# Natural channel runs in a block-diagonal operand 80 columns wide, and a token list from rounded 32-bit one-hot matrices

### Which function is being tuned?

```python
# attention: 16 heads of 16 channels, 31 causal taps, B = 4, T = 2048, C = 256
w = softmax(einsum('btc,fc->btf', x, w_lin).reshape(B, T, H, K), -1)
we[b, h, t, s] = w[b, t, h, s - t + 30]   # 0 outside 0 <= s - t + 30 < 31
out = einsum('bhts,bhsr->bhtr', we, x.reshape(B, T, H, R))

# feed-forward: 8192 tokens, 16 experts, top 2, and a shared expert of 704
rw, sel = top_k(softmax(x @ gate_w.T), 2)          # rw normalised
expert_out[n] = sum over the 2 chosen e of rw * down_e(silu(gate_e(x)) * up_e(x))
out = expert_out + sigmoid(x @ shared_gate_w.T) * shared(x)

x = x + layernorm(attention(layernorm(x)))
x = x + layernorm(feed_forward(layernorm(x)))
```

### What was edited?

In the attention, a slot of `xbd` is now stored with the channels in their natural order, 16 next to each other for each of the four heads, instead of with the four heads interleaved; the ones go into a fifth slot of the same size, of which 4 of the 16 columns are used. The moving operand of a product is thus 80 columns wide instead of 68, and is read in runs of 16 elements instead of one element in four. The separate input `xp` is gone and `x` is read in both places; the buffer `zero` is 4 columns wide, and part of `av` takes its place as the source of the zero padding.

In the token list, `in_blk` and `in_row` are rounded 32-bit (`F32R`) instead of bf16. With bf16 the token number had to be sent as two parts, so `in_blk` had two one-hot matrices (2 x 144 columns). Now one instruction writes the token number less 4096 into 144 columns, and one addition makes `ids`. The larger `in_row` reaches into the place of expert 14, whose copy therefore waits until the lists are taken.

```diff
 SLOT_C = C // HS
-MW = SLOT_C + HS
+MW = SLOT_C + HC
 CB = 8
...
 
-    x_blk = xp.rearrange("(h u) (b j) c -> h (u b) j c", h=HALVES, j=J)
+    x_blk = x.rearrange("(h u) (b j) c -> h (u b) j c", h=HALVES, j=J)
     x_nat = x.rearrange("a (n p) c -> (a n) p c", p=P)
...
         probs = sb("probs", [P, NB, NG, J])
-        xbd = sb("xbd", [P, 2, CB + 1, MW, NG])
+        xbd = sb("xbd", [P, 2, CB + 1, HS + 1, NG, HC])
         am = sb("am", [P, 2, NG, CB, 2, J])
...
         graw, draw = raw
-        zero = sb("zero", [P, C])
+        zero = sb("zero", [P, 4])
         names = """ve_passed sp_passed w_in0 w_in1 w_hi w_lo zeros consts ident_ok places_ok gw_in padded
...
                 for k in range(HS):
-                    sp.dma_start(xbd[32 * k:32 * k + 32, q, :, HC * k:HC * k + HC, :].rearrange("p b r g -> p b (r g)"),
+                    sp.dma_start(xbd[32 * k:32 * k + 32, q, :, k].rearrange("p b g r -> p b (g r)"),
                                  xn_rows[bass.ds(start, CB + 1), :, k * SLOT_C:(k + 1) * SLOT_C].rearrange("b j c -> j b c")
...
                     sp.dma_start(gws[:], gw).then_inc(s["gw_in"], 16)
-                    sp.wait_ge(s["zeros"], 1)
+                    sp.wait_ge(s["zeros"], 2)
                     for a in range(BATCH):
-                        sp.dma_start(xn_d[a, 0], zero[0:J, 0:C]).then_inc(s["padded"], 16)
+                        sp.dma_start(xn_d[a, 0], av[0:J, 0, 0]).then_inc(s["padded"], 16)
 
...
         def _(po):
+            nc.gpsimd.memset(av[0:J, 0, 0], 0.0).then_inc(s["zeros"], 1)
             nc.gpsimd.memset(zero[:], 0.0).then_inc(s["zeros"], 1)
...
             nc.gpsimd.memset(ident[:], 0.0).then_inc(s["consts"], 1)
-            po.wait_ge(s["zeros"], 1)
+            po.wait_ge(s["zeros"], 2)
             po.wait_ge(s["consts"], 3)
...
                     po.wait_ge(s["norm_ok"], i + 4)
-                    nc.gpsimd.memset(xbd[part, :, :, SLOT_C + k:SLOT_C + k + 1, :], 1.0).then_inc(s["places_ok"], 1)
+                    nc.gpsimd.memset(xbd[part, :, :, HS, :, k:k + 1].rearrange("p q b g r -> p (q b) g r"), 1.0).then_inc(s["places_ok"], 1)
                     nc.gpsimd.affine_select(out=mask[part, 0], in_=mask[part, 0], compare_op=ALU.is_ge, fill=0.0, base=-2,
...
                     nc.vector.reciprocal(rs[:, t].rearrange("p (k g) -> p g k", g=NG),
-                                         pv[:, :, SLOT_C:MW]).then_inc(s["rs_ok"], 1)
+                                         pv[:, :, SLOT_C:SLOT_C + HS]).then_inc(s["rs_ok"], 1)
                     ve.wait_ge(s["rs_ok"], m + 1)
...
                             ins = nc.tensor.matmul(pso[q][t][J * b:J * b + J, g * MW:(g + 1) * MW],
-                                                   am[:, q, g, e, side], xbd[:, q, e + side, :, g],
+                                                   am[:, q, g, e, side], xbd[:, q, e + side, :, g, :],
                                                    start=(g == 0 and side == 0), stop=(g == NG - 1 and side == 1),
...
         col = sb("col", [P, NBK], BF16)
-        ids_f = sb("ids_f", [P, NBK])
-        own_i = sb("own_i", [P, 2], I32)
-        own = sb("own", [P, 2])
+        col_f = sb("col_f", [P, NBK])
+        own_i = sb("own_i", [P, NT], I32)
+        own = sb("own", [P, NT])
         gap = sb("gap", [P, NT])
...
         rest = parts.put("rest", [P, LATE, E], F32, half_h + 10240)
-        in_row = parts.put("in_row", [P, 2 * GROUP, P], BF16, 15 * 3 * C * 4)
-        in_blk = parts.put("in_blk", [P, 2 * GROUP, 2, NBK], BF16, (E + 13) * 3 * C * 4)
+        in_row = parts.put("in_row", [P, 2 * GROUP, P], F32R, 14 * 3 * C * 4)
+        in_blk = parts.put("in_blk", [P, 2 * GROUP, NBK], F32R, (E + 13) * 3 * C * 4)
         names = """e_in0 e_in1 e_hi iota_ok below_ok gap_ok exp_ok both_ok sums_ok cs_ok bcol_ok turn_ok
...
             nc.gpsimd.iota(col_i[:], pattern=[[1, NBK]], base=0, channel_multiplier=0).then_inc(s["iota_ok"], 1)
-            nc.gpsimd.iota(own_i[:], pattern=[[0, 2]], base=0, channel_multiplier=1).then_inc(s["iota_ok"], 1)
+            nc.gpsimd.iota(own_i[:], pattern=[[P, NT]], base=-T // 2, channel_multiplier=1).then_inc(s["iota_ok"], 1)
             for g in range(GROUPS):
...
                         e = COPY_AT[k]
+                        if e == 14:
+                            act.wait_ge(s["taken_ok"], GROUPS)
                         act.wait_ge(s[f"e_in{e % 2}"], e // 2 * 16 + 16)
...
                 done(v.tensor_copy(col[:], col_i[:]))
+                done(v.tensor_copy(col_f[:], col_i[:]))
                 v.scalar_tensor_tensor(row_f[:], blk_f[:], -float(P), slot_f[:], ALU.mult, ALU.add).then_inc(s["rows_ok"], 1)
...
                     t, k, w = j // TOPK, j % TOPK, j % (2 * GROUP)
-                    v.tensor_scalar(in_blk[:, w, 0], col[:], blk_f[:, k, t:t + 1], float(t), ALU.is_equal, ALU.mult)
-                    ins = v.tensor_scalar(in_blk[:, w, 1], col[:], blk_f[:, k, t:t + 1], own[:, 0:1], ALU.is_equal, ALU.mult)
+                    ins = v.tensor_scalar(in_blk[:, w], col_f[:], blk_f[:, k, t:t + 1], own[:, t:t + 1], ALU.is_equal, ALU.mult)
                 ins.then_inc(s["listed_ok"], 1)
...
                         ve.wait_ge(s["taken_ok"], GROUPS)
-                        done(v.tensor_copy(ids_f[:], pb[6][:, NBK:2 * NBK]))
-                        v.scalar_tensor_tensor(ids[:], pb[6][:, 0:NBK], float(P), ids_f[:], ALU.mult, ALU.add
-                                               ).then_inc(s["ids_ok"], 1)
+                        v.tensor_scalar(ids[:], pb[6][:, 0:NBK], T / 2, None, ALU.add).then_inc(s["ids_ok"], 1)
                     sh.inner_low(ve, n, m)
...
                     w = j % (2 * GROUP)
-                    ins = nc.tensor.matmul(pb[6][:, 0:2 * NBK], in_row[:, w], in_blk[:, w].rearrange("p v w -> p (v w)"),
+                    ins = nc.tensor.matmul(pb[6][:, 0:NBK], in_row[:, w], in_blk[:, w],
                                            start=(j == 0), stop=(j == LISTS - 1), skip_group_check=True)
...
     ring = np.concatenate([taps, taps[:, KS - 1:]], 1)[:, [(k - 1) % J for k in range(2 * J)]]
-    ring = ring.reshape(HEADS, 2 * J, HS, NG, HC).swapaxes(3, 4).reshape(HEADS, 2 * J, C)
     ring = ring.reshape(HS, NG, 2 * J, C).swapaxes(0, 1).reshape(HEADS, 2 * J, C)
...
     we = np.concatenate([gu, i["L0_ffn_w_down"]], 2)
-    xp = i["L0_attn_x"].reshape(BATCH, SEQ, HS, NG, HC).swapaxes(3, 4).reshape(BATCH, SEQ, C)
-    named = dict(x=i["L0_attn_x"], xp=xp, wd=wd, gw=gw, wsh=wsh, wdn=wdn, we=we)
+    named = dict(x=i["L0_attn_x"], wd=wd, gw=gw, wsh=wsh, wdn=wdn, we=we)
     return {k: np.ascontiguousarray(v) for k, v in named.items()}
```

More of the change, by code:

```diff
@@ L48, in wait_apart, with build_program @@
     eng.sem_inc(passed, 1)
-def build_program(nc, x, xp, wd, gw, wsh, wdn, we, out):
+def build_program(nc, x, wd, gw, wsh, wdn, we, out):
     first_d = nc.dram_tensor("first_stores", [8, P, 4], F32).ap()
@@ L83, in build_program @@
         sh = Shared(nc, sems, split, turned, ynt_d, shgate, pb)
-        attention(nc, x, xp, wd, gw, wsh, wdn, split, raw, rows, sems, turned, sh, xn_d, yn_d, ynt_d, x2_d, ident, ones, neg_half, eps, logits, top, banks, pb)
+        attention(nc, x, wd, gw, wsh, wdn, split, raw, rows, sems, turned, sh, xn_d, yn_d, ynt_d, x2_d, ident, ones, neg_half, eps, logits, top, banks, pb)
         work = Area(ctx, nc, "work", 3 * 8192)
@@ L164, in skewed, with attention @@
         step(i, i % 2)
-def attention(nc, x, xp, wd, gw, wsh, wdn, split, raw, rows, sems, turned, sh, xn_d, yn_d, ynt_d, x2_d, ident, ones, neg_half, eps, logits, top, banks, pb):
-    x_blk = xp.rearrange("(h u) (b j) c -> h (u b) j c", h=HALVES, j=J)
+def attention(nc, x, wd, gw, wsh, wdn, split, raw, rows, sems, turned, sh, xn_d, yn_d, ynt_d, x2_d, ident, ones, neg_half, eps, logits, top, banks, pb):
+    x_blk = x.rearrange("(h u) (b j) c -> h (u b) j c", h=HALVES, j=J)
     x_nat = x.rearrange("a (n p) c -> (a n) p c", p=P)
```

### Where does the old version spend its time?

One profiled execution on the slowest core, in us unless ns is written; L12 is line 12 of the kernel. 1 busy time (PEld: TensorE's weight loads), 2 busy tenths in 40 slices (PEclk: granted clock), 3 DMA queues, 4 the chain that ended last, 5 costly groups with the idle time before them and its releaser, 6 DMA issues.

```text
span 1026.9 us, 26709 instructions
## 1 busy us (share of the span) xinstructions
PE 948.8 (92%) x9256; PEld 836.0 (81%) x9256; DVE 841.0 (82%) x2182; ACT 525.1 (51%) x1213; POOL 563.0 (55%) x811
## 2 busy tenths in 40 slices
PE   4997899799789978899999999999999999999995
PEld 3786788687678866678888889999999888888884
DVE  4997998788799866888888578888888688888888
ACT  4893345678334444434333555555555355445552
POOL 3451555622055440047887466666564388786774
PEclk9998999899899969999999999999999999999998
DMA  5633578733268851022231375565667546755654
GB/s 156 183 114 72 168 218 257 238 114 114 67 172 217 250 183 65 22 81 88 88 90 60 95 176 173 180 176 178 178 178 160 189 132 223 224 179 184 188 176 154
DMA packets 155809, 158.16 MB, mean 154 GB/s; under 512 B 52528, under 2 KB 135600, under 8 KB 155696
## 3 DMA queue, kind: packets, MB, share of 16 engines
q1 hardware_dynamic: 137648, 113.98, 36.2%
q0 software_dynamic: 13056, 35.67, 13.2%
q10 hardware_dynamic: 4992, 6.95, 2.3%
HBM read 91.90 MB, written 64.63 MB: 152 GB/s over the span
## 4 chain that ended last, share of the span: by engine, by line
PE 35%; DVE 18%; ACT 4%; issue 2%; DMA 1%; POOL 1%; SPq 0%; DVEq 0%; POOLq 0%; ACTq 0%
PE bank L1244 11%; PE bank L781 10%; PE bank L797 5%; PE bank L1260 5%; PE bank L1229 3%; DVE hf L761 3%; DVE hl L767 2%; DVE in_blk L1065 2%; ACT hh L744 2%; DVE in_blk L1064 2%; PE bank L1253 1%; DVE cx L1490 1%; DVE el L1072 1%; DVE cff L1442 1%; DVE cff L1447 1%
## 5 line engine op out<-in xcount | busy, mean ns | idle before, releaser
L836 POOL DMA_INDIRECT xg<-yn_scratch,ids x144 | 137.7, 956 | 87.8 <-PE bank L1229 68.0
L1381 POOL DMA_INDIRECT cy<-expert_rows,slots x128 | 140.2, 1095 | 57.3 <-issue 37.3
L781 PE MATMUL bank<-yh,gh 128*128 128x512 f32 x352 | 141.8, 403 | 11.5 <-DVE hf L761 11.5
L744 ACT ACTIVATE hh<-hf 128x512 fp32r<-128x512 f32 x96 | 60.7, 633 | 177.6 <-DVE hf L761 177.6
L660 PE MATMUL bank<-xbd,am 128*32 128x68 f32 x4096 | 138.3, 304 | 13.4 <-DMA xbd<-xn_scratch 8.1
L781 PE MATMUL bank<-yh,gl 128*128 128x512 f32 x352 | 141.6, 402 | 0.0
L781 PE MATMUL bank<-yl,gh 128*128 128x512 f32 x352 | 140.3, 399 | 0.0
L660 PEld LDWEIGHTS bank<-xbd,am 128*32 128x32 f32 x4096 | 122.9, 130 | 21.0 <-issue 10.0
L938 POOL TENSOR_SCALAR in_row<-col,row_f 128x128 bf16<-128x128 bf16 x128 | 92.8, 741 | 77.4 <-DVE row_f L1049 49.9
L797 PE MATMUL bank<-dh,hh 128*128 128x256 f32 x384 | 108.8, 289 | 3.0 <-DVE hh L767 2.7
L797 PE MATMUL bank<-dl,hh 128*128 128x256 f32 x384 | 105.7, 280 | 0.0
(11 more groups left out here) (185 smaller groups left out, 2623.8 us busy)
## 6 DMA issues: line engine op xcount, KB each, us to landing
expert_rows<-yo SPq DMA_DIRECT2D x144, 128.0 KB
xbd<-xn_scratch SPq DMA_DIRECT2D x128, 72.0 KB, 2.4
xt<-xp SPq DMA_DIRECT2D x32, 256.0 KB, 2.9
xn_scratch<-xn SPq DMA_DIRECT2D x64, 128.0 KB, 2.8
xr<-x SPq DMA_DIRECT2D x32, 256.0 KB, 3.7
x_scratch<-x SPq DMA_DIRECT2D x32, 256.0 KB, 3.7
yn_scratch<-yn SPq DMA_DIRECT2D x32, 256.0 KB, 3.7
ynt_scratch<-ynt SPq DMA_DIRECT2D x32, 256.0 KB, 4.6
```

What stands on the lines that cost most here:

```text
L744: self.nc.scalar.activation(self.hh[0:f, g], self.hf[0:f, k], ACT.Copy).then_inc(self.s["hh_ok"], 1)
L781: ins = self.nc.tensor.matmul(self.pb[2 * k + half][:], w[:, c, col:col + P], y[:, n % 2, c, :], start=(j == 0), stop=(j == 5))
L836: return nc.gpsimd.indirect_dma_start(out=to, out_offset=None, in_=yn_d.rearrange("n p c -> (n p) c"), in_offset=bass.IndirectOffsetOnAxis ...
L1381: nc.gpsimd.indirect_dma_start(out=y[:, r, t, j], out_offset=None, in_=yg_d, in_offset=bass.IndirectOffsetOnAxis(ap=slots[:, 2 * unit + t, ...
```

### How long did it take before?

| | |
|---|---|
| time, median of 3 runs | 1025.83 us (1024.89 to 1029.94) |
| the profiled execution's own time | 1028.7 us |
| its span in the profile | 1026.9 us |
| TensorE matmul (PE) busy | 948.8 us, 92% |
| TensorE weight load (PEld) busy | 836.0 us, 81% |
| VectorE (DVE) busy | 841.0 us, 82% |
| GpSimd (POOL) busy | 563.0 us, 55% |
| ScalarE (ACT) busy | 525.1 us, 51% |
| attention products L660 on PE | 138.3 us busy, 4096 records |
| `in_row` L938 on POOL | 92.8 us busy, 741 ns each |

### What did the forecast say?

The prediction took TensorE to bound both changed stages, with VectorE close behind. It summed 3 us for attention width, 16 for the list product and 4 back from VectorE to 15 us more: 1040 us, range 1014 to 1052.

### Did it help?

About level: a run takes 0.42% less time than it did.

The changed kernel takes 1022.56 us (median of 11 runs, 1017.59 to 1027.24) against 1025.83 us for the kernel before (median of 11 runs, 1024.73 to 1029.94). The ratio is 0.9958, with a 95% interval of 0.994 to 0.9976: faster, by 0.4%. The profiled execution took 1020.14 us, its span is 1018.4 us.

The account below looks back on a forecast made before the run.

Parts of the forecast that it names:

- most likely slower: Whole kernel: slower by over 0.5% had chance 0.50, faster by over 0.5% 0.36, within 0.5% 0.14.
- The narrow rounded product: Token list: 144-column 32-bit product falls back to 250 to 290 ns, 16 to 21 us in all; held slightly more likely.
- the same sum: Whole kernel, likeliest case: 3 + 16 - 4 = 15 us more, giving 1040 us.
- the other guess: Token list: the 144-column product keeps the wide rounded product's rate, 67 to 75 ns, and 26 steps save 7 us.
- Who fills a step of the list: Token list: TensorE fills a step, 4.83 us, so VectorE's saved 36 us returns only 1 to 3 us.
- What spaces the attention products: Attention products: weight loads or issue mostly set the 33 ns between records; streaming would need 17 ns.
- 3 us for the width, perhaps a little back for the runs: Attention products: 12 more columns cost 0 to 10 us, likeliest 3; reading in runs could give a little back.
- The opening claim: Attention and token list: TensorE bounds both stages the change touches, with VectorE close behind; no size given.

### Why was the prediction wrong?

Predicted were 1040 us (1014 to 1052), most likely slower; measured were 1022.56 us, 0.4% faster than before. The main cause of the gain is the token list, which became 4.4 us shorter, and in it VectorE: one one-hot instruction instead of two for each of the 128 lists. With the list part alone the kernel took 1019.04 us (ratio 0.9938, 0.9916 to 0.9961), with the attention part alone 1025.15 us (0.9995, 0.9975 to 1.0015).

**The narrow rounded product.** The prediction held it slightly more likely that a rounded 32-bit product below 256 columns falls back to the plain 32-bit rate and costs 250 to 290 ns, 16 us in all. It cost 102 ns, less than the 126 ns of the bf16 product of 288 columns that it replaced. This is the step that turned the sign: with 102 ns the same sum has about 3 us less where it had 16 us more. No row showed such a product, and the guess was made without any. What holds it above the 67 to 75 ns of the other guess is the weight load: a product of 72 columns, added behind each, cost 104 ns as well.

**Who fills a step of the list.** The prediction added 2.78, 0.63 and 1.42 us of TensorE and took the step for TensorE's, with 1 to 3 us to be had from VectorE. That sum was read at 557 us, at the end of the list. From 470 to 492 us the chain of the kernel before runs through VectorE, nearly half of it in the two one-hot instructions. With the bf16 product of before cut to half its columns, the list took 116.5 us, no less than the 115.9 us of before; with an instruction more on VectorE in the changed kernel it took 120.5 instead of 111.5 us. With VectorE relieved the list became 4.4 us shorter, and then TensorE stopped it: 0.52 us more on TensorE in each step passed through to the end in full, 13.4 us. About 1.8 of the 4.4 us needed TensorE's shorter step too, by an estimate from 4.83 and 4.76 us a step; no run separates them.

**What spaces the attention products.** The prediction took the 33 ns between two records to be weight loads or issue, because by the rate of the transposes the stream would need only 17 ns. The 17 ns came out right by luck, from two slips that cancel. The transposes it read stood at the lower clock (0.50 from 122.5 to 125.6 us); at the upper one they start 109 instead of 213 ns apart. And it halved their time for the two records of a product, although a transpose leaves one record (128 for the 128 transposes). With the halving undone, the lower clock gives about 34 ns, which is what those rows show (33), so they gave no reason to leave the stream out. With the same 68 columns stored in runs of four elements the distance was 17 ns at the upper clock and 31 at the lower. One element in four, 16 bytes apart, took 33 ns at either: half the rate at the upper clock, next to nothing lost at the lower. The term "3 us for the width, perhaps a little back for the runs" should have been 36 us less on TensorE: 138.3 to 102.1 us busy.

**What that was worth.** Next to nothing, so this error did not show in the time. The opening claim was that TensorE bounds both stages, with VectorE close behind. In the steady chunks of the attention TensorE did work without a gap (19.00 of 19.00 us), 5.83 to 5.86 us a chunk. What the claim left out is a limit less than 0.1 us behind it: a chunk took 5.80 us before and 5.77 us after, counted by VectorE's masks. With a mask product taken from VectorE it stayed at 5.78 us; with GpSimd's addition waiting for one tile of ScalarE instead of two, it fell to 5.63 us. So a loop between GpSimd and ScalarE holds the chunk of the changed kernel (scales 2.1 us, two normalisations 2.1 us, two additions 1.4 us), with VectorE 0.15 us behind it. With 80 columns still read one in four, 38 ns a record, TensorE took 6.45 us a chunk and the kernel 12 us more. What the change gave back was slack, and in it the granted clock fell from 0.92 to 0.82 between 90 and 145 us.

Not settled: why the products' saving gives nothing even where attention chunks and taps overlap, and what the lower clock costs there. The attempt to keep the clock up with extra products raised it to 0.89 but cost about 24 us by itself, and why it cost so much is open too.

### What carries over to other kernels?

Before a saving is priced, follow the releases round one period of the steady state: in the changed kernel the engines that were busy for 96% and 73% of the stretch both stood outside the loop that set it, and the loop ran over the two that were busy for a third and a half. An engine that works without a gap can still be worth nothing: here the next limit stood less than 0.1 us a chunk behind it. Before a rate is carried from one row to another, look at the granted clock of both and at how many records an instruction leaves. Read the chain at several places of a stage: at its end it ran on TensorE, in its middle on VectorE. A moving operand of 32-bit elements is best stored so that four neighbours are read together. Whether that pays in time depends on how far behind TensorE the next limit stands. A wider operand (12 us lost) shows that TensorE is near the limit, and not what taking work from it would bring.

### What did the runs show of the hardware?

- At the upper clock, products with 32-bit elements read 16 bytes apart took twice the time: 33 against 17 ns a record at 68 columns, 38 against 19 ns at 80. Runs of four elements were as good per column as runs of sixteen.
- Read 16 bytes apart, 68 columns took 33 ns a record at either level of the clock; read in runs, 17 ns at the upper and 31 ns at the lower level, and 80 columns 19 and 36 ns.
- A rounded 32-bit product with a new 128x128 weight operand took 102 to 104 ns at 144 and at 72 columns as a mean of five, 111 ns from start to start within them; a bf16 one of 144 columns took 66 ns, of 288 columns 126 ns.
- With less work on TensorE its clock fell: at the lower level the same 64 records took 2.29 us instead of 1.24 us. The kernel with runs of four, 100.9 us of products, had a granted clock of 0.77 between 265 and 330 us, where the kernel before had 0.92, at the same total time.
- The one-hot instruction on VectorE took 350 ns with 32-bit operands and 308 ns with bf16 ones.
